# Image convolution in 64-row blocks on four quarters of the TensorE array, with the seams spread over the loop

### Which function is being tuned?

```python
xz = jnp.einsum('oc,bchw->bohw', in_proj_w, x)
xc, z = (xz[:, :C], xz[:, C:])
xc = jax.lax.conv_general_dilated(xc, conv_w, (1, 1), 'SAME', dimension_numbers=('NCHW', 'OIHW', 'NCHW'), feature_group_count=C) + conv_b[None, :, None, None]
xc = jax.nn.silu(xc)
u = xc.reshape(B, C, L)          # read by the two scans that follow
```

### What does the change do?

A band is now 64x64. Each 128-row block is two blocks of 64 rows, and the four images are two pairs, so that four matmuls (two row halves of the array by two column halves) stand where one stood, each in its own quarter. The output tile holds two images of 64 rows in its lower partitions and two in its upper ones; a channel is stored by four DMAs of 256 KB. There are three seams instead of one. Their rows are loaded by 48 DMAs on GpSimd's queue, each of one image row for all 96 channels; they are computed after every sixth channel, in two parts, and stored with 24 DMAs at the end. Only the border columns are zeroed. The loops of TensorE and ScalarE are written out.

```diff
@@ unit_constants @@
-    rows = np.stack([np.eye(128, k=1 - dy) for dy in range(3)], axis=1).astype(np.float32)
-    seams = np.stack([np.kron(np.eye(SEAM * B), np.eye(4, k=1 - dy)[:, 1:3]) for dy in range(3)],
+    rows = np.stack([np.tile(np.eye(64, k=1 - dy), (2, 1)) for dy in range(3)], axis=1).astype(np.float32)
+    seams = np.stack([np.kron(np.eye(B), np.kron(np.eye(4, k=1 - dy)[:, 1:3], np.eye(SEAM))) for dy in range(3)],
                      axis=1).astype(np.float32)
     group = np.kron(np.eye(C // 3), np.ones((3, 3))).astype(np.float32) / np.float32(3)
@@ image_convs @@
-    whole = d["u"].rearrange("(b c) (t p w) -> c p t b w", c=C, p=128, w=W)
+    quarters = d["u"].rearrange("(b c) (k p w) -> c p k b w", c=C, p=64, w=W)
     xc = d["xc"].rearrange("c (b h) w -> c b h w", b=B)
     u = d["u"].rearrange("(b c) (h w) -> c b h w", c=C, w=W)
     T = H // 128
-    GROUPS = T * B // 2
+    GROUPS = H // 64
+    CUTS = GROUPS - 1
+    CUT_PARTS = ((0, 2), (2, 3))
     NS = C // SEAM
     KS, MS = SEAM * B * 4, SEAM * B * 2
     SLOTS = 3
     STEPS = 6
     assert STEPS == SEAM
     with core.stage() as k:
-        rows = k.sb("v_rows", [128, 3, 128])
+        rows = k.sb("v_rows", [128, 3, 64])
         taps = k.sb("v_taps", [128, C * 9])
         cb = k.sb("v_cb", [128, C])
         xi = k.sb("v_xi", [128, SLOTS, T, B, W + 2])
-        band = k.sb("v_band", [128, 2, 3, 128])
+        band = k.sb("v_band", [128, 2, 3, 64])
         cbc = k.sb("v_cbc", [128, 2])
-        uo = k.sb("v_uo", [128, SLOTS, T, B, W])
+        uo = k.sb("v_uo", [128, SLOTS, GROUPS, 2, W])
         seams = k.sb("v_seams", [KS, 3, MS])
         seam_taps = k.sb("v_seam_taps", [KS, NS * 9])
         seam_cb = k.sb("v_seam_cb", [MS, NS])
         seam_band = k.sb("v_seam_band", [KS, NS * 3 * MS])
-        seam_x = k.sb("v_seam_x", [KS, NS, W + 2])
-        seam_u = k.sb("v_seam_u", [MS, NS, W])
+        seam_x = k.sb("v_seam_x", [KS, NS, CUTS, W + 2])
+        seam_u = k.sb("v_seam_u", [MS, NS, CUTS, W])
...
+        def by_group(rows_of):
+
+            return rows_of.rearrange("(g c) b h w -> c g b h w", c=SEAM)
...
                 def store(c, s):
-                    for t in range(T):
-                        sp.dma_start(whole[c, :, t, :, :], uo[:, s, t, :, :]).then_inc(u_out[s], 16)
+                    for b in range(B):
+                        h = b // 2
+                        sp.dma_start(quarters[c, :, :, b, :], uo[64 * h:64 * h + 64, s, :, b % 2, :]
+                                     ).then_inc(u_out[s], 16)
...
-                for g in range(NS):
-                    for b in range(B):
-                        sp.dma_start(seam_x[b * SEAM * 4:(b + 1) * SEAM * 4, g, 1:W + 1],
-                                     xc[g * SEAM:(g + 1) * SEAM, b, H // 2 - 2:H // 2 + 2, :]).then_inc(seam_in, 16)
...
-                    sp.wait_ge(u_out[s], (C // SLOTS + 1) * (16 * T))
-                for g in range(NS):
-                    sp.wait_ge(seam_acted, g + 1)
-                    for b in range(B):
-                        sp.dma_start(u[g * SEAM:(g + 1) * SEAM, b, H // 2 - 1:H // 2 + 1, :],
-                                     seam_u[b * SEAM * 2:(b + 1) * SEAM * 2, g, :]).then_inc(seam_out, 16)
-                sp.wait_ge(seam_out, 16 * NS * B)
+                    sp.wait_ge(u_out[s], (C // SLOTS + 1) * (16 * B))
+                sp.wait_ge(seam_acted, len(CUT_PARTS) * NS)
+                for b in range(B):
+                    for r in range(2):
+                        for cut in range(CUTS):
+                            first = (b * 2 + r) * SEAM
+                            sp.dma_start(by_group(u)[:, :, b, 63 + 64 * cut + r, :],
+                                         seam_u[first:first + SEAM, :, cut, :]).then_inc(seam_out, 16)
+                sp.wait_ge(seam_out, 16 * 2 * CUTS * B)
+
+            @block.gpsimd
+            def _(pool):
+                for b in range(B):
+                    for r in range(4):
+                        for cut in range(CUTS):
+                            first = (b * 4 + r) * SEAM
+                            pool.dma_start(seam_x[first:first + SEAM, :, cut, 1:W + 1],
+                                           by_group(xc)[:, :, b, 62 + 64 * cut + r, :]).then_inc(seam_in, 16)
 
             @block.vector
             def _(dve):
-                nc.vector.memset(seam_x[:], 0.0)
-                nc.vector.memset(xi[:], 0.0).then_inc(zeroed, 1)
+                for side in range(2):
+                    edge = slice(side * (W + 1), side * (W + 1) + 1)
+                    nc.vector.memset(xi[:, :, :, :, edge].rearrange("p s t b e -> p (s t b) e"), 0.0)
+                    ins = nc.vector.memset(seam_x[:, :, :, edge].rearrange("k g c e -> k (g c) e"), 0.0)
+                ins.then_inc(zeroed, 1)
...
-                with pe.Fori(0, C // STEPS) as i:
+
+                def seam(i):
+
+                    pe.wait_ge(seam_built, 3 * (i + 1))
+                    if i == 0:
+                        pe.wait_ge(seam_in, 16 * 4 * CUTS * B)
+                    pe.wait_ge(acted, (i + 1) * (STEPS * GROUPS) + GROUPS)
+                    for part, (first, end) in enumerate(CUT_PARTS):
+                        for dx in range(3):
+                            lo = (i * 3 + dx) * MS
+                            mm = nc.tensor.matmul(pc[part][0:MS, 0:end - first, :], seam_band[:, lo:lo + MS],
+                                                  seam_x[:, i, first:end, dx:dx + W],
+                                                  start=(dx == 0), stop=(dx == 2))
+                        mm.then_inc(seam_made, 1)
+
+                for i in range(C // STEPS):
                     for j in range(STEPS):
                         pe.wait_ge(banded, i * STEPS + (j + 1))
                         pe.wait_ge(x_in[j % SLOTS], (i * 2 + (j // SLOTS + 1)) * (16 * T))
-                        for g in range(GROUPS):
-
-                            pe.wait_ge(acted, i * (STEPS * GROUPS) + (j * GROUPS + g + 1))
-                            t, b = g // 2, g % 2 * 2
+                        for t in range(T):
+
+                            pe.wait_ge(acted, i * (STEPS * GROUPS) + (j * GROUPS + 2 * t + 2))
+                            if i and j == 0 and t == 0:
+                                pe.wait_ge(seam_acted, len(CUT_PARTS) * i)
+                            core.apart(pe)
                             for dx in range(3):
-                                mm = nc.tensor.matmul(pc[j % 2 * GROUPS + g][:], band[:, j % 2, dx, :],
-                                                      xi[:, j % SLOTS, t, b:b + 2, dx:dx + W],
-                                                      start=(dx == 0), stop=(dx == 2))
-                            mm.then_inc(made, 1)
-                pe.wait_ge(seam_built, 3 * NS)
-                pe.wait_ge(seam_in, 16 * NS * B)
-                pe.wait_ge(acted, (C + 2) * GROUPS)
-                for g in range(NS):
-                    if g >= 2 * GROUPS:
-
-                        pe.wait_ge(seam_acted, g - 2 * GROUPS + 1)
-                    for dx in range(3):
-                        lo = (g * 3 + dx) * MS
-                        mm = nc.tensor.matmul(pc[g % (2 * GROUPS)][0:MS, 0, :], seam_band[:, lo:lo + MS],
-                                              seam_x[:, g, dx:dx + W], start=(dx == 0), stop=(dx == 2))
-                    mm.then_inc(seam_made, 1)
+                                for r in range(2):
+                                    lines = slice(64 * r, 64 * r + 64)
+                                    for h in range(2):
+                                        mm = nc.tensor.matmul(pc[j % 2 * GROUPS + 2 * t + r][64 * h:64 * h + 64],
+                                                              band[lines, j % 2, dx, :],
+                                                              xi[lines, j % SLOTS, t, 2 * h:2 * h + 2, dx:dx + W],
+                                                              start=(dx == 0), stop=(dx == 2))
+                                    if dx == 2:
+                                        mm.then_inc(made, 1)
+                    seam(i)
 
             @block.scalar
             def _(act):
                 nc.scalar.preload_act_table(ACT.Silu)
                 act.sem_inc(acted, 2 * GROUPS)
-                with act.Fori(0, C // STEPS) as i:
+                act.wait_ge(consts, 96)
+                for i in range(C // STEPS):
                     for j in range(STEPS):
 
-                        act.wait_ge(u_out[j % SLOTS], (i * 2 + (j // SLOTS + 1)) * (16 * T))
+                        act.wait_ge(u_out[j % SLOTS], (i * 2 + (j // SLOTS + 1)) * (16 * B))
                         for g in range(GROUPS):
 
                             act.wait_ge(made, i * (STEPS * GROUPS) + ((j + 3) * GROUPS + g + 1))
-                            nc.scalar.activation(uo[:, j % SLOTS, g // 2, g % 2 * 2:g % 2 * 2 + 2, :],
```

(14 more changed lines are left out.)

### What did one profiled run look like?

How to read it: one execution, slowest core, us unless ns; L and a number is a source line. 1 busy time by engine, 2 the same in 40 slices (tenths; PEclk the granted TensorE clock), 3 DMA queues, 4 the chain that set the end, 5 groups by cost and what they waited for, 6 DMA issues and landing times. The chain is left out here.

```text
span 11148.8 us, 140331 instructions
## 1 busy us (share of the span) xinstructions
PE 9684.3 (87%) x43298; PEld 5120.9 (46%) x43298; DVE 6961.8 (62%) x7455; ACT 5900.0 (53%) x7562; POOL 3274.9 (29%) x1956
## 2 busy tenths in 40 slices
PE   7266888886898898988999899979998999899999
PEld 2024666654777777776333344423332333333333
DVE  9995334343666666666333222269998999755555
ACT  7324454443555555555233222269897777655555
POOL 0000000000323333332000000057776777644444
PEclk8677878787999999999999999999999999999999
DMA  6604566665777777785999666644545777799999
GB/s 169 172 25 108 160 184 173 166 188 165 241 233 248 242 245 247 236 257 171 311 337 336 218 204 204 200 143 174 179 171 210 267 260 266 227 291 272 273 272 265
DMA packets 988690, 2427.22 MB, mean 218 GB/s; under 512 B 456050, under 2 KB 655762, under 8 KB 828690
## 3 DMA queue, kind: packets, MB, share of 16 engines
q1 hardware_dynamic: 523538, 1920.00, 55.5%
q0 software_dynamic: 69632, 402.69, 10.7%
q10 hardware_dynamic: 395264, 100.67, 4.1%
HBM read 1516.36 MB, written 906.76 MB: 217 GB/s over the span
## 5 line engine op out<-in xcount | busy, mean ns | idle before, releaser
L1576 POOL TENSOR_TENSOR s_db<-s_dl,s_ui 128x1024 f32<-128x1024 f32 x384 | 909.3, 2368 | 2089.6 <-DVE s_dl L1614 2089.6
L1570 POOL TENSOR_TENSOR s_acc<-s_yt,s_acc 128x1024 f32<-128x1024 f32 x384 | 908.0, 2365 | 504.8 <-DVE s_yt L1609 256.1
L1292 PE MATMUL v_pc<-v_xi,v_band 128*128 128x512 f32 x2304 | 993.4, 594 | 46.9 <-DVE v_band L1252 25.9
L1603 DVE TENSOR_TENSOR_SCAN s_hs<-s_da,s_hs,s_p_b 128x1024 f32<-128x1024 f32 x384 | 901.0, 2346 | 40.3 <-DVE s_p_b L1599 0.5
L1784 POOL TENSOR_TENSOR o_gt<-o_tn,o_zi 96x1024 f32<-96x1024 f32 x256 | 602.2, 2352 | 863.8 <-DVE o_tn L1767 862.2
L1464 PE MATMUL s_p_c<-s_xd,s_pick 128*128 128x512 f32 x1536 | 754.3, 614 | 16.4
L1464 PE MATMUL s_p_d<-s_xd,s_wdt 128*128 128x512 f32 x1536 | 737.0, 602 | 7.5 <-DVE s_dl L1614 5.8
L783 PE MATMUL d_p_o<-d_at,d_vt 128*96 128x128 f32 x4096 | 567.9, 299 | 188.5 <-DVE d_pr L943 173.7
L1292 PEld LDWEIGHTS v_pc<-v_xi,v_band 128*128 128x128 f32 x2304 | 436.9, 190 | 603.4 <-issue 603.4
L1765 DVE TENSOR_TENSOR o_tn<-o_p_y,o_rs 96x1024 f32<-96x1024 f32 x256 | 312.5, 1221 | 605.4 <-ACT o_rs L1741 605.4
L1144 DVE TENSOR_SCALAR p_xo<-p_px,p_bcur 96x1024 f32<-96x1024 f32 x256 | 327.7, 1280 | 577.1 <-PE p_pz L1114 566.8
(11 more groups left out here) (175 smaller groups left out, 20092.8 us busy)
## 6 DMA issues: line engine op xcount, KB each, us to landing
s_ui<-mid_u SPq DMA_DIRECT2D x384, 512.0 KB, 4.3
a_x<-in_x SPq DMA_DIRECT2D x128, 768.0 KB, 5.2
l_xr<-in_x SPq DMA_DIRECT2D x128, 768.0 KB, 7.4
mid_xg<-l_xn ACTq DMA_DIRECT2D x128, 768.0 KB, 7.3
mid_part<-l_xr POOLq DMA_DIRECT2D x128, 768.0 KB, 6.9
d_pr<-mid_part SPq DMA_DIRECT2D x128, 768.0 KB, 5.3
d_xw<-in_x SPq DMA_DIRECT2D x128, 768.0 KB, 5.4
mid_x<-d_pr SPq DMA_DIRECT2D x128, 768.0 KB, 7.6
```

The costliest lines, as they stand in the source:

```text
L1292: mm = nc.tensor.matmul(pc[j % 2 * GROUPS + g][:], band[:, j % 2, dx, :], xi[:, j % SLOTS, t, b:b + 2, dx:dx + W], start=(dx == 0), stop=( ...
L1570: nc.gpsimd.tensor_tensor(to, yt[:, g, :], to, ALU.add).then_inc(added, 1)
L1576: nc.gpsimd.tensor_tensor(db[:, m, :], dl[:, m, :], ui[:, ss, gg, :], ALU.mult).then_inc(gained, 1)
L1603: nc.vector.tensor_tensor_scan(hs[:, m % 4, r], da[:, m % 2, r], p_b[:, r], hs[:, (m + 1) % 4, last:last + 1], ALU.mult, ALU.add).then_inc ...
```

### How fast was the old version?

| | |
|---|---|
| time, median of 3 | 11141.65 us (11132.41 to 11169.88) |
| profiled execution, its own time | 11150.48 us |
| its span | 11148.8 us |
| first and last band matmul start | 6238.0 and 7251.7 us |
| last seam matmul start, last seam store issue | 7273.7 and 7306.4 us |
| TensorE busy, whole span | 9684.3 us (87%) |
| granted TensorE clock, mean | 0.917 |

### What happened to the run time?

New time over old: 0.9739, so faster.

The kernel after takes 10855.74 us (median of 4, 10837.05 to 10864.36), against 11141.42 us before: a ratio of 0.9739, 95% interval 0.9726 to 0.9752. It is faster by 286 us; 362 were forecast, and the time lies inside the range of 10710 to 10890.

What follows compares the result with a forecast made beforehand. It took TensorE (635 to 740 us) and DMA (636 us) as two close limits on the loop, set at 690 us. 11142 - 325 (loop) - 15 (start) - 25 (tail) was rounded to 10780 us, range 10710 to 10890.

Steps and rivals of the forecast that it cites:

- Four quarters side by side, 0.47 to 0.57 us per set: Band loop: four overlapping quarter matmuls replace two full records of 0.43 us, taking 0.47 to 0.57 us per set.
- TensorE would need 635 to 740 us for the loop, DMA 636, together 690: Band loop, 96 channels: TensorE 635 to 740 us, DMA 636 us at 327 GB/s; 690 us taken, 325 less than before.
- the 54 us laid on top: Band loop: 690 us was taken where DMA needed 636, because two limits were close and there were three slots.
- The start gains 15 us: Start of the convolution: 46.9 us of waits lost before, 20 us of wait for GpSimd's 48 loads after, gain about 15.
- the sum: Whole kernel: 11142 less 325 for the loop, 15 for the start and 25 for the tail, rounded to 10780 us.
- 46.9 us of waits less 20: Start: 46.9 us lost behind the zeroing and SyncE's seam loads before; 20 us of wait counted for GpSimd's loads.
- the 1014 us of the loop: Band loop before the change: about 1014 us, 10.6 us per channel, the base for the 325 us gain.
- The tail gains 25 us: Seams and stores at the end: some 55 us with 64 stores, 25 to 30 us with 24, gain about 25.
- The start-and-loop term: Start and band loop of the convolution: gains of 15 us and 325 us.

### Why was the prediction right in direction and range, and 76 us too low?

The main cause of the gain is that TensorE's four quarters run at once, so that four 64x64 matmuls do in one turn what took two full ones, and that this took the loop from TensorE's limit to that of the DMA engines. The 4608 quarter records kept TensorE busy for 522.8 us where the 2304 full ones took 993.4, 0.454 us for a set of four against 0.43 us for one full record, of which it replaces two; the DMA share went from 0.63 to 1.00, and the pace from 10.6 to 6.74 us per channel. When the row halves were made to share one half of the array, so that two quarters did the work of four, the kernel took 11470.1 us in its one run, more than the 11141.4 before the change.

Point by point:

- **Four quarters side by side, 0.47 to 0.57 us per set.** Right in the mechanism, and a little pessimistic in the size: 0.454 us. It was read from half-array products elsewhere in the kernel (0.236 and 0.283 us per record), and both kinds of halves combined.
- **TensorE would need 635 to 740 us for the loop, DMA 636, together 690.** Too high. TensorE alone needs 6.19 us per channel, 594 us; with a quarter of the traffic taken away the pace fell to just that, 6.19 us, and the kernel took 10798.4 us in its one run. DMA holds it at 6.74 us, 647 us for 96 channels, at 312 GB/s where 327 were reckoned. Three slots were enough to keep the DMA engines at 1.00, so the 54 us laid on top for two limits so close weren't needed. The forecast left out SyncE, whose six issues per channel took 6.19 us of the 6.74, and still 5.6 in a kernel whose DMA engines were at 0.48; it comes as close to the limit as TensorE.
- **The start gains 15 us, since the seam loads leave SyncE's queue and must only land by channel six.** This is the step that failed. It counted a wait of TensorE for the loads, and not what they do to the channel loads beside them. For 110 us the DMA engines were at a share of 1.1 and moved 87 GB/s in all, and channel loads landed after 53.0 us instead of 4.8. The seam loads cost 85 us: without them the kernel took 10770.8 us. From the start of the stage to the last band matmul the kernel after took 736.4 us, where the sum had 690.1 (1030.1 - 325 - 15). The term is also uneven in itself: 46.9 us of waits less 20 are 27, not 15, and 21 of the 46.9 were already in the 1014 us of the loop. Against a miss of this size that is small.
- **The tail gains 25 us, since there are 24 stores instead of 64.** The other step that failed. It counted the stores and left out that together they carry three times the bytes, 96 KB each instead of 12. A 12 KB one took 0.7 us to issue, a 96 KB one 2.28 us: 46.9 us from the first issue to the last, where the 64 took 48.7. From the last band matmul to the scans went from 58.5 to 66.3 us: a loss of 8 in place of a gain of 25.
- **The total.** The start-and-loop term is 46 us over the sum and the tail 33, which is 79 of the stage, beside 76 in the time. The 46 us are a loss of about 89 at the start that was not foreseen, less 43 of a loop better than forecast. That the time still fell into the range was partly luck: the two misses together are 122 us, and without the 43 the other way it would have come out above 10890.

Why are the seam loads slow? Not for their queue in the main: on SyncE's queue, ahead of the later channel loads, the kernel took 10820.6 us, 35 us less, and they still moved only 76 GB/s. There they held SyncE, which issued nothing else for 62.8 us, while the DMA engines stood at 0.42. It is that each puts its 96 rows into 6 partitions. With the same rows and the same queue, but one row for each of 96 partitions, each landed in 8.3 us instead of 47.5, and the kernel took 10782.6 us, 73 of the 85 us. The Trainium skill has this in SBUF — State Buffer, section Door 1: The DMA port swizzle: bandwidth goes by the SBUF ports that the partitions reach. Six neighbours that begin at a multiple of six reach two of 16. By that page's 27 GB/s for a port it is an estimate of 54 GB/s for one DMA at a time. The seam stores at the end measured 50, the loads 43 on GpSimd's queue and 76 on SyncE's, so the traces agree in the direction and not closely in the number.

What stays open: whether it is the partitions alone, as the spread loads were also cut into fewer packets (2304 instead of 3814); why the six-partition shape fills the DMA engines from GpSimd's queue and not from SyncE's; whether the tail would shrink with its stores spread, or the loop with two stores per channel, neither of which was tried.

### What carries over to other kernels?

Where a matmul only uses its full array because the block was cut that way, and the matrix is banded, four blocks of 64x64 in four quarters do the work in half the turns; then look for what comes next, which here was DMA at 0.63, and let that share set the most there is to gain. Price a DMA by the partitions that its SBUF side touches, and not only by its bytes or the number of DMAs: a prefetch that no one waits for still delays everyone when it takes 3.5 times the engine time per byte. To put side work on an idle queue takes it out of the order of the busy queue, not off the DMA engines. And when a store is cut in two, count what its issues cost the engine that makes them.

### What did the runs show of the hardware?

- On GpSimd's queue the six-partition loads took 215 us of an engine per MB, the same bytes over 96 partitions 62, and the ordinary channel loads beside them 194 and 65 (0.475 x 16 x 34 us / 4.00 MB): the slow loads slow what runs beside them. A share of 1.0 does not tell that the engines move much: it stood at 103 and 79 GB/s and at 312 GB/s in the same stage.
- With the order changed so that six records of one quarter follow one another, TensorE still had 2.6 side by side: 0.164 us per record, where starts in the order of the program, with a turn of 0.43 us within a quarter, would give at least 5 x 0.43 / 6 = 0.36 us, or 17 us for the 48 records of a channel. A channel took 8.45 us. The Trainium skill, in TensorE: Matmul & The Clock Gate, Part 3, says that matmuls start and end in program order. The measurement differs from that here. What lets a later quarter start ahead of an earlier one isn't shown.
- With two quarters in place of four, TensorE was busy for 495.36 of 500 us and yet had a mean granted clock of 0.78, between its two levels of 1.2 and 2.4 GHz: 1.00 from 6500 to 6600 us and 0.56 from 6600 to 6700, busy for over 99 us of each. The same records on four quarters had 0.99, with TensorE busy for less of the time.
